# Dispatch of a third mixture by rows in place of ids, a schedule made in the stage before, and mixtures that load weights from their start

## The edit

Four things are changed. The schedule's steps no longer form a stage: GpSimd makes their constant tables in the causal phase, during its last batch, in memory that is free by then, and VectorE runs the same steps as the end of its causal stream. The final phase no longer writes its tokens and their ids. SyncE writes zeros into 2560 slots of 256 floats (8 experts x 320) at the phase's start, and GpSimd scatters the normalised rows themselves, 1 KB each, into their slots; the table of ids, its fill in the first stage and the copy of the tokens are gone. The third mixture therefore has no ids: GpSimd loads each block's 320 rows by three plain transfers, and the first three blocks' at once. In both mixtures SyncE asks for the weights from the start of the stage.

```diff
+SCHEDULE_BUFFERS = (("s_count_i", [P, E2], I32), ("s_blocks", [P, E2], F32), ("s_ends", [P, E2], F32),
+                    ("s_move", [P, E2], F32), ("s_first", [P, BLOCKS], F32), ("s_expert", [P, BLOCKS], F32),
+                    ("s_slot", [P, BLOCKS], F32), ("s_moved", [P, 2 * B * NT], F32))
+
+
+def schedule_views(m):
+
+    views = {}
+    for rows, names in ((m.n, (("column", 2 * B * NT), ("hot", 2 * B * NT), ("past", BLOCKS), ("start", BLOCKS))),
+                        (m.y, (("number", BLOCKS), ("upto", E2), ("grid", E2)))):
+        at = 0
+        for name, n in names:
+            views["s_" + name] = rows[:].rearrange("p t d -> p (t d)")[:, at:at + n * E2].rearrange("p (n e) -> p n e", e=E2)
+            at += n * E2
+    return views
+
+
+def schedule_tables(nc, pool, k):
+    nc.gpsimd.memset(k["s_upto"][:], 1.0).then_inc(k["s_zeroed"], 1)
+    nc.gpsimd.iota(k["s_number"][:], pattern=[[1, BLOCKS], [0, E2]], base=0, channel_multiplier=0,
+                   allow_small_or_imprecise_dtypes=True).then_inc(k["s_made"], 1)
+    nc.gpsimd.iota(k["s_column"][:], pattern=[[0, 2 * B * NT], [1, E2]], base=0, channel_multiplier=0,
+                   allow_small_or_imprecise_dtypes=True).then_inc(k["s_made"], 1)
+    pool.wait_ge(k["s_zeroed"], 1)
+
+    nc.gpsimd.affine_select(out=k["s_upto"][:], in_=k["s_upto"][:], compare_op=ALU.is_ge, fill=0.0, base=0,
+                            pattern=[[1, E2], [-1, E2]], channel_multiplier=0).then_inc(k["s_made"], 1)
+
+
+def schedule_steps(nc, m, dve, link, k):
...
 
+            def load_rows(i):
+                slot = place(pool, i, "slot")
+                for t in range(nt):
+                    pool.dma_start(k["xg"][0:tiles[t], i % RX, t, :], tokens[bass.ds(slot + starts[t], tiles[t]), :])\
+                        .then_inc(x_in[i % RX], 16)
+
+            if table is None:
+                for i in range(blocks):
+                    if i >= RX:
+                        pool.wait_ge(k["turned"], i - RX + 1)
+                        pool.wait_ge(x_in[i % RX], 16 * nt * (i // RX))
+                    load_rows(i)
+                return
             load_ids(0)
...
-            sp.wait_ge(x_in[0], 16 * nt)
             load_weights(0)
...
-            sp.dma_start(table3[0:DROPPED, :].rearrange("(p n) o -> p (n o)", p=P), k["blank_i"][:, 0:DROPPED // P])\
-                .then_inc(k["filled"], 16)
...
+    order.put(UNITS * (B - 1) + 20, "tables")
...
+            dve.wait_ge(k["ptargeted"], B)
+            schedule_steps(nc, m, dve, link, k)
...
+                if kind == "tables":
+                    pool.wait_ge(k["ladded"], upto("ladd", B - 1, DC - 1))
+                    schedule_tables(nc, pool, k)
+                elif kind == "lroot":
...
                 elif kind == "pscatter":
                     pool.wait_ge(k["ptargeted"], g + 1)
+                    if g == 0:
+                        pool.wait_ge(k["cleared"], 16 * E2)
                     for t in range(NG2):
-                        u = g * NG2 + t
                         nc.gpsimd.indirect_dma_start(
-                            out=table[:, :], out_offset=bass.IndirectOffsetOnAxis(ap=k["targets"][:, g, t:t + 1], axis=0),
-                            in_=m.token_ids[:, u:u + 1], in_offset=None).then_inc(k["scattered"], 16)
+                            out=slots[:, :], out_offset=bass.IndirectOffsetOnAxis(ap=k["targets"][:, g, t:t + 1], axis=0),
+                            in_=k["n"][:, g, t, :], in_offset=None).then_inc(k["scattered"], 16)
             pool.wait_ge(k["scattered"], 16 * G * NG2)
 
         @block.sync
         def _(sp):
-            for kind, g, n in STEPS:
-                if kind == "pcopy":
-                    sp.wait_ge(k["papplied"], upto("papply", g, n))
-                    sp.dma_start(batch_rows(tokens, NB * g + n), k["n"][:, g, NT * n:NT * n + NT]).then_inc(k["pcopied"], 16)
-            sp.wait_ge(k["pcopied"], 16 * B)
+            sp.wait_ge(k["blank"], 1)
+            for e in range(E2):
+                sp.dma_start(slots[e * CAPACITY:(e + 1) * CAPACITY, :].rearrange("(p n) d -> p n d", p=CAPACITY // NC),
+                             k["zero"][0:CAPACITY // NC].unsqueeze(1).to_broadcast([CAPACITY // NC, NC, D]))\
+                    .then_inc(k["cleared"], 16)
+            sp.wait_ge(k["cleared"], 16 * E2)
 
...
+            v.memset(k["zero"][:], 0.0).then_inc(k["blank"], 1)
...
-        schedule_stage(nc, m)
...
-        final_phase(nc, m, loc["l3"], w, results2, tokens3, table3)
-        sparse_mixture_stage(nc, m, "mx3", (P, P, CAPACITY - 2 * P), E2, single_place, tokens3, table3, results3,
+        final_phase(nc, m, loc["l3"], w, results2, slots3)
+        sparse_mixture_stage(nc, m, "mx3", (P, P, CAPACITY - 2 * P), E2, single_place, slots3, None, results3,
```

More of the change, by code:

```diff
@@ L561, in batch_rows @@
     return dram[bass.ds(b * S, S), :].rearrange("(t p) d -> p t d", p=P)
[L564 to L574, removed]
-    shift = BLOCK.bit_length() - 1
[L576 to L623, removed]
@@ new lines, in schedule_steps, with over @@
+def schedule_steps(nc, m, dve, link, k):
+    choices = 2 * B * NT
+    shift = BLOCK.bit_length() - 1
+    def over(ap, n):
+        return ap.unsqueeze(1).to_broadcast([P, n, E2])
+    link(nc.vector.tensor_scalar(k["s_count_i"][:], m.used2[:], float(BLOCK - 1), None, ALU.add))
+    link(nc.vector.tensor_scalar(k["s_count_i"][:], k["s_count_i"][:], shift, None, ALU.arith_shift_right))
+    link(nc.vector.tensor_copy(k["s_blocks"][:], k["s_count_i"][:]))
+    dve.wait_ge(k["s_made"], 3)
+    link(nc.vector.tensor_tensor(k["s_grid"][:], k["s_upto"][:], over(k["s_blocks"][:], E2), ALU.mult))
+    link(nc.vector.tensor_reduce(k["s_ends"][:], k["s_grid"][:], AX_X, ALU.add))
+    link(nc.vector.tensor_tensor(k["s_past"][:], k["s_number"][:], over(k["s_ends"][:], BLOCKS), ALU.is_ge))
+    link(nc.vector.tensor_reduce(k["s_expert"][:], k["s_past"][:], AX_X, ALU.add))
+    link(nc.vector.tensor_tensor(k["s_start"][:], k["s_past"][:], over(k["s_blocks"][:], BLOCKS), ALU.mult))
+    link(nc.vector.tensor_reduce(k["s_first"][:], k["s_start"][:], AX_X, ALU.add))
+    link(nc.vector.tensor_tensor(k["s_first"][:], k["s_number"][:, :, 0], k["s_first"][:], ALU.subtract))
+    link(nc.vector.tensor_scalar(k["s_first"][:], k["s_first"][:], float(BLOCK), None, ALU.mult))
+    link(nc.vector.tensor_scalar(k["s_slot"][:], k["s_expert"][:], float(TOKENS), None, ALU.mult))
+    nc.vector.tensor_tensor(m.block_slot[:], k["s_slot"][0:1], k["s_first"][0:1], ALU.add)
+    nc.vector.tensor_scalar(m.block_expert[:], k["s_expert"][0:1], float(E2 - 1), None, ALU.min)
+    link(nc.vector.tensor_tensor(k["s_move"][:], k["s_ends"][:], k["s_blocks"][:], ALU.subtract))
+    link(nc.vector.tensor_scalar(k["s_move"][:], k["s_move"][:], float(BLOCK), None, ALU.mult))
+    link(nc.vector.scalar_tensor_tensor(k["s_move"][:], k["s_column"][:, 0, :], -float(TOKENS), k["s_move"][:],
+                                        ALU.mult, ALU.add))
+    experts = m.pair_experts[:].rearrange("p t c -> p (t c)")
+    link(nc.vector.tensor_tensor(k["s_hot"][:], k["s_column"][:],
+                                 experts.unsqueeze(2).to_broadcast([P, choices, E2]), ALU.is_equal))
+    link(nc.vector.tensor_tensor(k["s_hot"][:], k["s_hot"][:], over(k["s_move"][:], choices), ALU.mult))
+    link(nc.vector.tensor_reduce(k["s_moved"][:], k["s_hot"][:], AX_X, ALU.add))
+    nc.vector.tensor_tensor(m.pair_rows[:].rearrange("p t c -> p (t c)"), k["s_moved"][:],
+                            m.pair_slots[:].rearrange("p t c -> p (t c)"), ALU.add)
@@ L813, in _, with constant_stage @@
                 ins.then_inc(k["summed"], 1)
-def constant_stage(nc, m, loc, places, delta, tau, first, table1, table2, table3, results3):
+def constant_stage(nc, m, loc, places, delta, tau, first, table1, table2, results3):
     ctx_in, pt, lens = places
@@ L937, in _ @@
                 sp.dma_start(loc[tag].c[:], loc[tag].wc[D:2 * D, :].rearrange(chunks, p=P)).then_inc(k["tail"], 16)
-            sp.wait_ge(k["filled"], 64)
+            sp.wait_ge(k["filled"], 48)
             sp.wait_ge(k["sent"], 48)
@@ L1657, in causal_phase @@
             "selected divided pcentred pshifted pnormed pcopied pturned pnt_out plogged plread pdiff pexped ppicked pranked prread "
-            "ptargeted scattered restored vset got0 got1 got2 got3")
+            "ptargeted scattered restored vset s_zeroed s_made got0 got1 got2 got3")
     bufs = (("qs", [P, RH, HALF, S], BF16), ("ks", [P, RH, HALF, S], BF16), ("v", [P, 2, NT, H, HP], F32),
@@ L1672, in causal_phase @@
             ("lst", [P, NT, 6], F32), ("lmv", [P, NT, 2], F32), ("st", [P, NT, 6], F32),
-            ("mv", [P, NT, 2], F32), ("rs", [P, NT], F32), ("half", [P, NT], F32), ("scr", [P, NT], F32))
+            ("mv", [P, NT, 2], F32), ("rs", [P, NT], F32), ("half", [P, NT], F32), ("scr", [P, NT], F32)) + SCHEDULE_BUFFERS
```

(26 more changed lines are left out.)

## The computation

```python
# causal layer: y = x + layernorm(attn)
topv, topi = jax.lax.top_k(flat @ gate_W, 2)
combine = jnp.sum(jax.nn.one_hot(topi, E) * softmax(topv)[..., None], axis=1)
h = jax.nn.relu(jnp.einsum('nd,edf->enf', flat, W1) + b1[:, None, :])
eo = jnp.einsum('enf,efd->end', h, W2) + b2[:, None, :]
moe = jnp.einsum('ne,end->nd', combine, eo)

# last layer: tokens = layernorm(x), 2048 x 256
capacity = int(np.ceil(1.25 * T / num_experts))          # 320
probs = jax.nn.softmax(tokens @ gate_w.T, axis=-1)
mask = jax.nn.one_hot(jnp.argmax(probs, axis=-1), 8)
ranks = jnp.cumsum(mask, axis=0) - 1.0
keep = (ranks < capacity) * mask
sec_mask = jax.nn.one_hot(ranks.astype(jnp.int32), capacity) * keep[:, :, None]
dispatch = jnp.einsum('tec,td->ecd', sec_mask, tokens)   # expert x slot x 256
h = jax.nn.relu(jnp.einsum('ecd,edh->ech', dispatch, w1) + b1[:, None, :])
expert_out = jnp.einsum('ech,ehd->ecd', h, w2) + b2[:, None, :]
out = x + jnp.einsum('tec,ecd->td', probs[:, :, None] * sec_mask, expert_out)
```

## Baseline

| | |
|---|---|
| median of 3 runs | 2066.96 us (2062.42 to 2070.98) |
| profiled execution, its own time | 2069.06 us |
| its span in the trace | 2067.5 us |
| mean granted TensorE clock, share of full speed | 0.881 |
| TensorE products busy | 1612.6 us (78%) |
| TensorE weight loads busy | 988.6 us (48%) |
| VectorE busy | 884.0 us (43%) |
| ScalarE busy | 756.2 us (37%) |
| GpSimd busy | 677.8 us (33%) |
| bytes moved by DMA | 174.76 MB, mean 85 GB/s |

### Profiler output for the unedited kernel

The page is one execution under the profiler, slowest core; times in us unless marked ns, Lnnn a source line. Parts: engine busy times, 40 slices in busy tenths (PEclk is TensorE's granted clock), DMA queues, the critical chain, the costliest instruction groups (busy, mean ns, idle before and its releaser), DMA issues. The chain is left out here.

```text
span 2067.5 us, 25510 instructions
## 1 busy us (share of the span) xinstructions
PE 1612.6 (78%) x8294; PEld 988.6 (48%) x8294; DVE 884.0 (43%) x2304; ACT 756.2 (37%) x1342; POOL 677.8 (33%) x1150
## 2 busy tenths in 40 slices
PE   6798989988998679546878985299999934618993
PEld 3233333333333447434445543188888833516772
DVE  3466665666664655323465674111111127510111
ACT  2365655765656204212444553022222212301210
POOL 2542554554210344434334312332212041125103
PEclk9899999999999679856898997599999976558997
DMA  5632323323220815305513320356565620005432
GB/s 157 97 60 50 45 32 47 48 32 63 33 32 1 179 20 139 99 23 73 71 37 57 41 44 12 101 175 198 177 204 174 194 64 28 21 22 178 157 106 88
DMA packets 155043, 174.76 MB, mean 85 GB/s; under 512 B 30632, under 2 KB 138717, under 8 KB 154913
## 3 DMA queue, kind: packets, MB, share of 16 engines
q1 hardware_dynamic: 138113, 145.13, 29.9%
q0 software_dynamic: 14208, 25.53, 4.9%
q10 hardware_dynamic: 2592, 2.49, 0.4%
HBM read 111.00 MB, written 23.36 MB: 65 GB/s over the span
## 5 line engine op out<-in xcount | busy, mean ns | idle before, releaser
L1455 DVE TENSOR_REDUCE ctxat_mx<-banks 128x1 f32<-128x512 f32 x512 | 334.0, 687 | 190.4 <-PE banks L1233 189.9
L1403 ACT ACTIVATE ctxat_probs<-banks 128x1024 f32<-128x1024 f32 x256 | 261.1, 1024 | 176.9 <-PE banks L1254 171.9
L752 ACT ACTIVATE mx_hidden<-banks,mx_b 128x256 f32<-128x256 f32 (+1 forms) x248 | 121.0, 488 | 462.9 <-PE banks L727 462.9
L739 PE MATMUL banks<-mx_w,mx_hidden 128*128 128x256 f32 (+1 forms) x1120 | 251.2, 382 | 4.0 <-ACT mx_hidden L752 1.2
L727 PE MATMUL banks<-mx_xt,mx_w 128*128 128x256 f32 (+1 forms) x992 | 239.5, 400 | 9.0 <-DMA mx_b<-in_m_b 9.0
L739 PEld LDWEIGHTS banks<-mx_w,mx_hidden 128*128 128x128 f32 (+1 forms) x1120 | 202.8, 184 | 46.1 <-ACT mx_hidden L752 10.1
L727 PEld LDWEIGHTS banks<-mx_xt,mx_w 128*128 128x128 f32 x992 | 191.5, 194 | 52.2 <-issue 14.2
L1233 PE MATMUL banks<-ctxat_ks,ctxat_qs 99*128 99x512 bf16 x512 | 190.1, 390 | 29.9 <-DVE ctxat_mx L1455 25.5
L2056 DVE TENSOR_REDUCE causal_mx<-banks 128x1 f32<-128x128 f32 (+3 forms) x256 | 119.4, 487 | 116.0 <-PE banks L1818 113.1
L660 POOL DMA_INDIRECT mx_xg<-tokens,mx_ids x70 | 72.4, 1034 | 269.7 <-PE banks L713 221.0
L1254 PE MATMUL banks<-ctxat_qs,ctxat_ks 101*128 101x512 bf16 x512 | 154.9, 384 | 3.2 <-DMA ctxat_qs<-ctxat_mt 2.6
(11 more groups left out here) (500 smaller groups left out, 2611.1 us busy)
## 6 DMA issues: line engine op xcount, KB each, us to landing
mx_w<-in_m_w SPq DMA_DIRECT2D x62, 1024.0 KB, 6.8
ctxat_ks<-ctxat_kp SPq DMA_DIRECT2D x96, 128.0 KB
ctxat_qs<-ctxat_qp SPq DMA_DIRECT2D x96, 128.0 KB, 4.6
results<-mx_res SPq DMA_DIRECT2D x62, 128.0 KB, 1.7
causal_ks<-causal_kp SPq DMA_DIRECT2D x48, 128.0 KB, 4.6
causal_qs<-causal_qp SPq DMA_DIRECT2D x48, 128.0 KB, 6.9
results<-expert_res SPq DMA_DIRECT2D x46, 128.0 KB, 2.0
mx_b<-in_m_b SPq DMA_DIRECT2D x31, 128.0 KB, 6.9
```

The lines of the kernel that those rows point to most:

```text
L739: ins = nc.tensor.matmul(m.ps[0:tiles[t], 6 + u % 2, 0:D], k["hidden"][:, i % 2, f, starts[t]:starts[t] + tiles[t]], k["w2"][:, i % 2, f, ...
L752: nc.scalar.activation(k["hidden"][:, i % 2, f, :], m.ps[:, 2 + n % 4, 0:rows], ACT.Relu, bias=k["b1"][:, i % 2, f:f + 1]).then_inc(k["rel ...
L1403: nc.scalar.activation(k["probs"][:, u % 4, :, :], m.ps[:, at:at + 2, :], ACT.Exp)\
L1455: v.tensor_reduce(k["mx"][:, g % 2, n // HG % NT, n % HG:n % HG + 1], m.ps[:, u % 2, :], AX_X, ALU.max)\
```

## Forecast, written ahead of the run

No engine but a chain of transfers and stage borders was taken as the limit at both places. Minus 8, minus 1, minus 5.5 and plus 1.5 gave minus 13 us: 2054 us, from 2046 to 2062.

## On the chip

The kernel now needs 0.97% less time.

The changed kernel takes 2046.94 us (median of 4 runs, 2043.58 to 2050.05), the kernel before 2067.2 us beside it (2062.42 to 2070.98): ratio 0.9903, with a 95% interval of 0.9874 to 0.9932, so 20 us less. The profiled execution took 2049.68 us, its span is 2048.1 us, and the mean granted clock is 0.884 (0.881 before): TensorE's work is the same, and its products are busy for 1611.8 us (1612.6 before).

The account below looks back on a forecast made before the run.

Parts of the forecast that it names:

- The step that failed: Final phase's last scatter: 1 KB rows replace 4-byte ids, whose landing and border already take 18.15 us; plus 1 us.
- The schedule: Between causal phase and second mixture: VectorE's steps move under the id scatters, ids asked for at about 1312; minus 8 us.
- Early weights in the second mixture: Second mixture's start: at most 4.4 us to gain, but ids meet weight traffic; minus 1 us, from minus 4 to plus 4.
- The third mixture's start: First request to first product: about 9 us in place of 14.35, ids and their wait gone; minus 5.5 us.
- The zeroing: Final phase: 2.6 MB of zeros written while results are gathered; plus 0.5 us.

## Afterwards

### Why the prediction was right in its direction and its range, and where its sum failed

The measured 2046.94 us lie just inside the foretold range of 2046 to 2062 us, and the kernel is faster, as was said. But the likeliest case was 2054 us, a gain of 13 us, and the gain was 20. The sum was near for a part of the terms only, and the term with the largest effect had the wrong sign. That the time still lies in the range is in part luck: the error of that one term, 11.7 us, taken alone would have put it near 2042 us.

**The main cause of the gain.** It is the last scatter of the final phase. In the kernel before, GpSimd waited 18.15 us after issuing the last 4-byte ids until the third mixture could start; with 1 KB rows in their place it waits 7.43 us. That is 10.7 of the 17.3 us that the two traces differ by from the causal phase on. The trace records when each scatter signals that it has landed, and so says which part of the wait fell: the last of the ids landed 12.0 us after the last issue had ended, the last of the rows 1.4 us, and the stage border behind it took 6.1 and 6.0 us. With the rows alone (slots zeroed, rows scattered and loaded, nothing else changed) the kernel took 0.991 of the time before, about as much as with the whole change (0.990); with all of the change but the rows it took 1.0025. And the kernel before with nothing new but 1 KB between its ids had a wait of 7.30 us there and took 0.993 of its time.

**The step that failed.** The prediction took the 18.15 us for landing and stage border that any scatter would have, and added 1 us because rows are larger than ids. It read the wait's length without asking what in it was peculiar to ids; the term should have been minus 10.7 us. Two things in the trace before could have raised the question. First, another border needed far less: between the second mixture and the final phase the last addition of results ends at 1673.98 us, and the next stage's first instruction stands at 1676.81, 2.8 us later, with a store in between (the border after the final phase is longer, 6.1 us, and still a third of the wait):

```profile
1673.56 0.42 DVE L776 TENSOR_TENSOR mx_res<-banks,mx_b 128x256 f32<-128x256 f32 x1 [3.03 <-PE banks L739]
1676.81 0.07 DVE L2473 MEMSET final_taken<- 128x8 uint32 x1 [2.83 <-PEq L66]
```

Secondly, the transfers of the ids were long over. The DMA part for the window from 1826 to 1856 us of the kernel before (40 equal slices of 0.75 us, GB/s):

```profile
GB/s 0 0 0 1 0 1 0 1 1 0 1 0 1 1 0 1 0 0 0 0 0 0 0 0 0 0 0 0 0 0 0 0 0 0 0 0 0 0 11 0
```

The last packets of ids stand at about 1838 us; then none is recorded for 16 us, up to one packet of instructions (the 11) just before the ids are read. The last landing signal came at 1849.08 us: for 11 us no packet moved and the landing was still missing, and the border took the rest. With the ids 64 bytes apart, and otherwise the kernel before, the wait was 7.30 us, and 1 KB apart the same 7.30 us, 1.2 us of it landing. So neither the small size of the ids nor the stage's end made the difference, but that they lie 4 bytes apart. An expert's tokens get neighbouring slots, so its ids are neighbours in the table. The Trainium skill ("DMA: Bandwidth & Descriptors", section "Anatomy of one DMA — SWDGE (gpsimd) path") says that the semaphore cannot fire until the last byte is confirmed in the target memory, and that this is most of a transfer's fixed 2 us. The trace fits that in kind, but the landing took 12.0 us here, not 2. The same page (section "Specifications") says that transfers under 512 B are done as read-modify-write. If that alone made the ids slow, their distance would not matter; the 7.30 us at 64 bytes and at 1 KB, against 7.43 us for 1 KB rows, show that it does.

**The schedule: right.** Moving it under the id scatters was to give 8 us. From the last id scatter of the causal phase to the second mixture's first request it is 14.48 us, and was 21.79: 7.3 us less. From the last landing signal to the request it went from 15.8 us, with the schedule stage in it, to 8.7; the landing itself stayed near 6 us, since those ids still lie 4 bytes apart.

**Early weights in the second mixture: the sign was wrong, within the stated limits.** Asking for the weights at the stage's start was put at minus 1 us, from minus 4 to plus 4. Measured: the first product comes 17.24 us after the request for ids, in place of 13.65, because the ids meet the weights' traffic (6.88 us until they landed, 2.00 before) and the gather behind them as well. With SyncE waiting for the first token rows again in that mixture alone it is 13.64 us. The prediction saw the conflict in the trace and weighed it too lightly.

**The third mixture's start: right in size, for one reason of the two.** With plain loads of rows in place of ids and gathers, and the weights beside them, 9 us were estimated from the first request to the first product, 5.5 us less than the 14.35 before; measured are 10.01 us, 4.3 less. But the early weights have no part in it: with rows and the weights held back until the rows had landed it was 9.76 us. The list of ids that is no longer fetched gives the gain.

**The zeroing: small, as said.** Writing zeros into the slots at the start of the final phase was put at plus 0.5 us. From the first gather of the final phase to its last scatter the traces with zeroing show 159.7 to 162.5 us, those without 159.7 to 161.5, so its cost is below what this comparison can tell. At the phase's start it can be seen: gathers land after a median of 5.7 us in place of 2.7 in the first stretch, but GpSimd issues one only every 1.25 us, and the later ones catch up.

**What the parts come to.** Foretold: minus 8, minus 1, minus 5.5, plus 1, plus 0.5. Measured in the traces: minus 7.3; plus 3.6 (and minus 1.5 in the blocks after, which other kernels with early weights did not repeat: 343.8 and 343.9 us against 343.87 before); minus 4.3; minus 10.7; plus 2.9 in the final phase, of which no more can be called the zeroing's than is said above. The gain by the rows was put 11.7 us too low; the early weights, the third mixture's start and the final phase together were put some 8 us too favourably. These errors partly cancel, which is why a sum with a wrong main term came within 7 us.

### What to carry to other kernels

When a scatter writes small elements to a table ordered by expert, read the time from its last issue to the next stage's first work. If the packets end long before that wait does, test the distance between neighbouring elements before the amount of data: at 64-byte distance the wait behind the ids was 11 us shorter than with ids side by side, and behind rows of 1 KB it was about as short (7.4 to 7.6 us against 7.3). Set the stage border apart first: 6 us of the wait stayed whatever was scattered. Asking for weights early pays only if nothing short and needed sooner shares the DMA engines with them; here 4 MB of weights delayed a list of ids of 1 KB by 5 us, and the first product came 3.6 us later.

### What the runs showed of the hardware that was not expected

- Scattered 4-byte writes to neighbouring addresses in device memory land late: behind eight scatters of 128 elements in the final phase the last landing signal came 12.0 and 13.5 us after the last issue with ids 4 bytes apart, 1.2 us at 64 bytes and at 1 KB, and 1.4 to 1.5 us with 1 KB rows. In the kernel before, the last packet had ended 11 us before that signal. In the causal phase's scatter, also of ids, it is 5.5 to 6.8 us at 4 bytes and 1.2 us at 1 KB; why neighbours cost twice as much in the final phase is open. What in memory holds such writes up was not tried.
- A list of 256 ids that meets 4 MB of weights lands about as late as 128 KB of rows that do. The issues of the changed kernel, from 1310 to 1330 us and from 1839 to 1852, and of the kernel before from 1855 to 1870, where the ids of the first two blocks, four of the six, come ahead of the weights (count, KB each, median us from issue to landing):

```profile
mx_ids<-table POOLq DMA_DIRECT2D x6, 0.5 KB, 6.6
```

```profile
mx_xg<-slots POOLq DMA_DIRECT2D x8, 128.0 KB, 6.0
```

```profile
mx_ids<-table POOLq DMA_DIRECT2D x6, 0.5 KB, 2.3
```
